# Two-layer graph network on one core: message table by parts of 512 nodes, late loads moved, and a rearranged gap between its edge stages

**Trace summary.** The page is one execution under the profiler, slowest core; times in us unless marked ns, Lnnn a source line. Parts: engine busy times, 40 slices in busy tenths (PEclk is TensorE's granted clock), DMA queues, the critical chain, the costliest instruction groups (busy, mean ns, idle before and its releaser), DMA issues.

```text
span 1534.3 us, 39888 instructions
## 1 busy us (share of the span) xinstructions
PE 1282.5 (84%) x13438; PEld 750.4 (49%) x13438; DVE 945.4 (62%) x2528; ACT 568.8 (37%) x1858; POOL 956.0 (62%) x1004
## 2 busy tenths in 40 slices
PE   3578788878888887788888989898889889876999
PEld 1245555555455555554344444444444445433567
DVE  5555656553445554545567776776776776768783
ACT  3233433333333433332334544454445433233510
POOL 0677777777777777750777777777777777730000
PEclk9698998989899999989989999999999999997999
DMA  7332333333332333325333343334333334320001
GB/s 231 104 89 69 82 76 81 75 82 82 83 76 76 110 83 110 76 55 199 113 111 109 110 115 112 113 113 113 113 112 112 114 111 114 113 85 0 1 18 37
DMA packets 80157, 144.88 MB, mean 94 GB/s; under 512 B 25531, under 2 KB 34267, under 8 KB 79449
## 3 DMA queue, kind: packets, MB, share of 16 engines
q0 software_dynamic: 40000, 81.98, 20.2%
q1 hardware_dynamic: 39960, 60.38, 13.1%
HBM read 136.04 MB, written 6.24 MB: 93 GB/s over the span
## 4 chain that ended last, share of the span: by engine, by line
PE 42%; POOL 16%; issue 15%; DVE 14%; DMA 6%; ACT 4%; DVEq 2%; SPq 0%; POOLq 0%; PEldq 0%; ACTq 0%; PEld 0%
POOL ring L459 14%; PE ps L1115 6%; PE ps L1088 5%; PE ps L1101 5%; DMA ring<-mtab,src 4%; DVE arena L1591 4%; PE ps L877 4%; PE ps L1271 4%; PE ps L1262 4%; POOL arena L470 3%; PE ps L1137 2%; PE ps L893 2%; DVE arena L1589 2%; ACT wfT L662 2%; PE ps L1124 2%
## 5 line engine op out<-in xcount | busy, mean ns | idle before, releaser
L470 POOL DMA_INDIRECT arena<-utab,src x500 | 475.1, 950 | 208.2 <-issue 142.4
L459 POOL DMA_INDIRECT ring<-mtab,src x500 | 480.7, 961 | 196.5 <-issue 187.4
L1448 DVE TENSOR_TENSOR arena<-ps,ring 128x1024 f32<-128x1024 f32 x125 | 153.0, 1224 | 232.3 <-PE ps L877 225.3
L1591 DVE TENSOR_TENSOR arena<-ps,arena 128x768 f32<-128x768 f32 x250 | 226.4, 947 | 0.0
L650 ACT ACTIVATE arena<-ps 128x512 f32<-128x512 f32 x195 | 117.4, 602 | 265.7 <-PE ps L1088 258.3
L1101 PE MATMUL ps<-arena 64*128 64x256 f32 x1008 | 144.3, 405 | 72.6 <-DVE arena L1591 71.9
L1115 PE MATMUL ps<-arena 128*8 128x128 f32 (+1 forms) x4000 | 172.6, 317 | 0.0
L1101 PEld LDWEIGHTS ps<-arena 64*128 64x128 f32 x1008 | 88.1, 187 | 142.7 <-issue 101.3
L877 PE MATMUL ps<-arena,ring 128*64 128x128 f32 x2000 | 153.9, 302 | 0.0
L1115 PEld LDWEIGHTS ps<-arena 128*8 128x8 f32 x4000 | 100.4, 93 | 85.7 <-issue 59.0
L1589 DVE TENSOR_TENSOR arena<-ps,arena 128x512 f32<-128x512 f32 x125 | 86.4, 691 | 87.6 <-issue 45.8
(11 more groups left out here) (251 smaller groups left out, 1796.8 us busy)
## 6 DMA issues: line engine op xcount, KB each, us to landing
arena<-in_eaT SPq DMA_DIRECT2D x125, 256.0 KB
ring<-mtab,src POOLq DMA_INDIRECT x500
arena<-utab,src POOLq DMA_INDIRECT x500
arena<-in_rbf SPq DMA_DIRECT2D x132, 32.0 KB
utab<-arena SPq DMA_DIRECT2D x4, 512.0 KB, 3.8
ring<-in_fw SPq DMA_DIRECT2D x2, 1024.0 KB, 7.0
XT<-in_xT SPq DMA_DIRECT2D x2, 1000.0 KB
out<-XT SPq DMA_DIRECT2D x15, 128.0 KB, 1.7
```

The costliest lines, as they stand in the source:

```text
L459: pool.indirect_dma_start(MR[:, n % 4, k, 0:H], None, mtab, bass.IndirectOffsetOnAxis(ap=src[:, 4 * n + k:4 * n + k + 1], axis=0)).then_in ...
L470: pool.indirect_dma_start(G1[:, n % NSLOT, k, :], None, utab, bass.IndirectOffsetOnAxis(ap=src[:, 4 * n + k:4 * n + k + 1], axis=0)).then_ ...
L1448: dve.tensor_tensor(RM[:, n % 2, :, :, :], ps[:, 1, 0:P].rearrange("p (t q) -> p t q", t=4).unsqueeze(3).broadcast_to([P, 4, KH, WIN]), SW ...
L1591: return dve.tensor_tensor(q[:, :, 3 * part - 2:3 * part + 1, :], tp[:, :, part + 1:part + 2, :].broadcast_to([P, 4, 3, H]), x[:, :, 1:4, ...
```

**Timings so far.**

| | before |
|---|---|
| median of three runs | 1533.91 us |
| profiled execution, its own time | 1536.12 us |
| its span in the trace | 1534.3 us |
| TensorE busy | 1282.5 us (84%) |
| VectorE busy | 945.4 us (62%) |
| ScalarE busy | 568.8 us (37%) |
| GpSimd busy | 956.0 us (62%) |
| first gather of the first stage starts | 44.88 us |
| last gather of the first stage starts | 676.69 us |
| first gather of the second stage starts | 729.13 us |
| first radial layer starts | 730.95 us |
| granted clock, 700 to 720 us | 0.83 of full speed |
| granted clock, 800 to 1300 us | 0.96 of full speed |

**Reference program.**

```python
xn  = layernorm(x)
msg = relu(bn(relu(bn(xn))[src] @ w1 + b1))              # 64 channels per edge
kern = (relu(edge_attr_128 @ kw1 + kb1) @ kw2 + kb2).reshape(-1, 65, 64)
upd = segment_sum((einsum('ejk,ek->ej', kern[:, 1:], msg) + kern[:, 0]) * ew, dst)
x   = x + bn(relu(bn(upd)) @ w2 + b2) + mix0(xn)         # mix0: linear attention and an MLP
x   = x + layernorm(x) @ weight.T + bias
xn  = layernorm(x)
up  = [xn0 @ W_up0, xn1 @ W_up1]                         # 256 channels per node
tpw = silu(silu(silu(edge_attr_16 @ M1) @ M2) @ M3) @ M4 # the radial layers
m   = products(tpw, up[src], edge_attr_4)
x   = x + node_update(segment_sum(m, dst), xn) + mix1(xn)
x   = x + top_half_mlp(x)
```

**Patch.** The node rows `x` are loaded first, in four parts, and the statistics, the normalizing, the table's rows and its store go by these parts of 512 nodes; ScalarE reads the relu from PSUM, and makes the copy `YT` after it. The reduction of the edge targets comes after the normalizing. Weights that the loop needs later are loaded behind the last store of the table (`s_xt`), and the transposed input `XT` inside the loop, with an added VectorE pass for its sum. In the gap, the radial layers no longer wait for the store of `utab`, ScalarE's queue issues that store, clearing and centring move into or ahead of the chunk, and the products that nobody reads are spread differently. Moves of tiles, semaphore declarations and the order of the second stage's weight loads are left out here.

```diff
+            def ldx(c, a, b):
+                ld(ROW[:, a:b, :], A["x"][a * P:b * P, :].rearrange("(t p) d -> p t d", p=P), f"s_x{c}")
+            ldx(0, 0, 4)
+            ld(bnt_, A["bnv"], "s_bnl")
+            ldx(1, 4, 8)
+            ldx(2, 8, 12)
+            ldx(3, 12, NT - 1)
+            sp.wait_ge(S["s_zero"], 1)
+            ld(ROW[0:LAST, NT - 1, :], A["x"][(NT - 1) * P:N, :], "s_x3")
+            ld(w1g.rearrange("p k h -> p (k h)"), A["w1g"], "s_id")
+            ld(ident, A["ident"], "s_id")
+            ld(ones, A["ones"], "s_id")
             ld(drI, A["dst_r"], "s_idx")
             ld(dstI, A["dst_l"], "s_idx")
-            sp.wait_ge(S["s_zero"], 1)
-            for c, (a, b) in enumerate(((0, 4), (4, 8), (8, NT - 1))):
-                ld(ROW[:, a:b, :], A["x"][a * P:b * P, :].rearrange("(t p) d -> p t d", p=P), f"s_x{c}")
-            ld(ROW[0:LAST, NT - 1, :], A["x"][(NT - 1) * P:N, :], "s_x2")
-            ld(bnt_, A["bnv"], "s_bnl")
-            ld(ident, A["ident"], "s_const")
+            ld(src[:, :], A["src_l"], "s_const")
             ld(iota8, A["iota8"], "s_const")
-            sp.wait_ge(S["s_zero"], 2)
-            ld(ones, A["ones"], "s_const")
-            ld(src[:, :], A["src_l"], "s_const")
             ld(ewt[:, :], A["ew"], "s_const")
             ld(mask32, A["mask32"], "s_const")
-            ld(w1g.rearrange("p k h -> p (k h)"), A["w1g"], "s_const")
             for d_, n_ in ((kw1, "kw1"), (kb1c, "kb1c"), (idd, "idd"), (w2g, "w2g"), (wV[0:CH, :], "wV"),
                            (bq, "bq"), (b1c, "b1c"), (b2c, "b2c"), (bfc, "bfc"), (boc, "boc"),
                            (l1v.rearrange("p v c -> p (v c)"), "l1v"), (brc, "brc"), (fb1, "fb1"),
-                           (bkvr, "bkvr"), (gkv, "gkv"), (bkv, "bkv"),
-                           (wkv.rearrange("p k c -> p (k c)"), "wkv"), (wqT.rearrange("p k c -> p (k c)"), "wqT"),
+                           (bkvr, "bkvr"),
+                           (wkv.rearrange("p k c -> p (k c)"), "wkv"), (W2S.rearrange("p q j -> p (q j)"), "W2S")):
+                ld(d_, A[n_], "s_w0")
+            def store_messages(c):
+                sp.wait_ge(S["s_mrow"], c + 1)
+                sp.dma_start(mtab[4 * c * P:4 * (c + 1) * P, :].rearrange("(t p) h -> p t h", p=P),
+                             MROW[:, 4 * c:4 * c + 4, :]).then_inc(S["s_mtab"], 16)
+            sp.wait_ge(S["s_span"], 1)
+            sp.dma_start(lod.rearrange("(p q) -> p q", q=4), lohi[0:125, 0:4]).then_inc(S["s_lod"], 16)
+            for c in range(2):
+                store_messages(c)
+            sp.wait_ge(S["s_lod"], 16)
+            sp.dma_start(LO[:, :], lod.rearrange("(a n) -> a n", a=1).broadcast_to([P, ET])).then_inc(S["s_lo"], 16)
+            for c in range(2, 4):
+                store_messages(c)
+            for d_, n_ in ((gkv, "gkv"), (bkv, "bkv"), (wqT.rearrange("p k c -> p (k c)"), "wqT"),
                            (w1m.rearrange("p k c -> p (k c)"), "w1m"), (w1p.rearrange("p k c -> p (k c)"), "w1p"),
                            (bu.rearrange("p k c -> p (k c)"), "bu"),
-                           (w2m.rearrange("p k c -> p (k c)"), "w2m"), (W2S.rearrange("p q j -> p (q j)"), "W2S"),
+                           (w2m.rearrange("p k c -> p (k c)"), "w2m"),
                            (wfT.rearrange("p k c -> p (k c)"), "wfT")):
-                ld(d_, A[n_], "s_w0")
-            for k in range(2):
-                ld(XT[:, k, 0:N], A["xT"][k * P:(k + 1) * P, :], "s_w0")
-            sp.wait_ge(S["s_span"], 1)
-            sp.dma_start(lod.rearrange("(p q) -> p q", q=4), lohi[0:125, 0:4]).then_inc(S["s_lod"], 16)
-            sp.wait_ge(S["s_lod"], 16)
-            sp.dma_start(LO[:, :], lod.rearrange("(a n) -> a n", a=1).broadcast_to([P, ET])).then_inc(S["s_lo"], 16)
-            sp.wait_ge(S["s_mrow"], 2)
-            sp.dma_start(mtab.rearrange("(t p) h -> p t h", p=P), MROW).then_inc(S["s_mtab"], 16)
+                ld(d_, A[n_], "s_xt")
...
+            sp.wait_ge(S["s_lt"], 8)
             with sp.Fori(0, npass) as j:
                 for n in range(QT + 12):
+                    if n == 8:
+                        for k in range(2):
+                            sp.dma_start(XT[:, k, 0:N], A["xT"][k * P:(k + 1) * P, :]).then_inc(S["s_xt"], 16)
...
-            store_up(npass * CQ, CQ)
-            sp.wait_ge(S["s_utab"], npass * (16 * CQ) + 16)
-            sp.sem_inc(S["s_step"], 1)
-            sp.wait_ge(S["s_yt"], UT)
...
+            pool.wait_ge(S["s_const"], 16 * NLOAD["s_const"])
+            pool.wait_ge(S["s_mtab"], 64)
...
-            rows_and_std(0)
-            act.wait_ge(S["s_bn"], 1)
+            def root(c):
+                act.wait_ge(lnvar[0], c + 1)
+                act.activation(std[:, 4 * c:4 * c + 4], var[:, 4 * c:4 * c + 4], ACT.Sqrt).then_inc(lnstd[0], 1)
             def message(c):
...
                 act.activation(MT[:, 512 * c:512 * c + 512], ps[0:H, 4 + c, :], ACT.Relu, bias=bnb[0:H, 2:3],
                                scale=bns[0:H, 2:3]).then_inc(S["s_mt"], 1)
+            act.wait_ge(S["s_bnvar"], 1)
+            act.activation(bns, bnt, ACT.Sqrt).then_inc(S["s_bnstd"], 1)
+            root(0)
+            root(1)
+            act.wait_ge(S["s_bn"], 1)
             for c in range(4):
                 for k in range(2):
                     act.wait_ge(colT[0], 2 * c + k + 1)
-                    act.activation(YT[:, k, 512 * c:512 * c + 512], ps[:, 2 * c % 4 + k, :], ACT.Copy).then_inc(col[0], 1)
-                for k in range(2):
-                    act.wait_ge(col[0], 2 * c + k + 1)
-                    act.activation(LT[:, k, 512 * c:512 * c + 512], YT[:, k, 512 * c:512 * c + 512], ACT.Relu,
+                    act.activation(LT[:, k, 512 * c:512 * c + 512], ps[:, 2 * c % 4 + k, :], ACT.Relu,
                                    bias=bnb[:, k:k + 1], scale=bns[:, k:k + 1]).then_inc(S["s_lt"], 1)
+                if c < 2:
+                    root(c + 2)
                 if c:
                     message(c - 1)
-            message(3)
+                if c == 3:
+                    message(3)
+                for k in range(2):
+                    act.activation(YT[:, k, 512 * c:512 * c + 512], ps[:, 2 * c % 4 + k, :],
+                                   ACT.Copy).then_inc(col[0], 1)
             act.sem_inc(S["s_relu"], 1)
             act.sem_inc(S["s_rc"], 1)
...
                         outer(j, n)
                 act.wait_ge(S["s_xnd"], (j + 1) * (16 * CQ))
+            act.wait_ge(S["s_moe"], npass * 8)
+            act.sem_inc(S["s_step"], 1)
+            act.memzero(acc1[:, 1:NA, :]).then_inc(S["s_acc1"], 1)
             for s in range(22):
                 chunk(npass * CQ, CQ, s)
+            act.wait_ge(S["s_upr"], npass * (2 * CQ) + 2)
+            act.sem_inc(S["s_step"], 1)
+            act.dma_start(utab[QN * CQ:NPAD, :].rearrange("(t p) h -> p t h", p=P),
+                          YC.rearrange("p (t d) -> p t d", d=D)).then_inc(S["s_utab"], 16)
...
+            def message_rows(c):
+                pe.wait_ge(S["s_mt"], c + 1)
+                for t in range(4):
+                    n = 4 * c + t
+                    tr = pe.transpose(ps[:, 4 + c, t * H:(t + 1) * H], MT[:, n * P:(n + 1) * P], ident[0:H, 0:H])
+                tr.then_inc(S["s_mtr"], 1)
+            pe.wait_ge(S["s_id"], 48)
             for c in range(4):
                 for k in range(2):
                     pe.wait_ge(lny[0], 4 * c + 4)
...
                         tr = pe.transpose(ps[:, 2 * c % 4 + k, t * P:(t + 1) * P], YROW[:, 4 * c + t, k * P:(k + 1) * P],
                                           ident)
                     tr.then_inc(colT[0], 1)
+                if c >= 2:
+                    message_rows(c - 2)
                 if c:
                     message(c - 1)
-            pe.wait_ge(S["s_npass"], 1)
+            message_rows(2)
+            pe.wait_ge(S["s_span"], 1)
+            pe.wait_ge(S["s_late"], 1)
+            pe.wait_ge(S["s_mrow"], 2)
+            for v in range(2):
+                tr = pe.transpose(ps[0:1, 5, v * P:v * P + 125], span[0:125, 2 * v:2 * v + 1], ident[0:125, 0:125])
+            tr.then_inc(S["s_span"], 1)
             message(3)
-            for i in range(2):
-                pe.wait_ge(S["s_mt"], 2 * i + 2)
-                for t in range(8):
-                    n = 8 * i + t
-                    tr = pe.transpose(ps[:, i, t * H:(t + 1) * H], MT[:, n * P:(n + 1) * P], ident[0:H, 0:H])
-                tr.then_inc(S["s_mtr"], 1)
+            message_rows(3)
             pe.wait_ge(S["s_w0"], 16 * NLOAD["s_w0"])
-            pe.wait_ge(S["s_mrow"], 2)
+            pe.wait_ge(col[0], 8)
+            pe.wait_ge(S["s_mrow"], 4)
...
+            pe.sem_inc(S["s_mlp"], 9)
             for s in range(22):
                 chunk(npass * CQ, CQ, s)
                 if s in (4, 13):
-                    spin(5, 256)
-            spin(7)
+                    spin(6, 256)
```

(136 more changed lines are left out.)

7 lines of the change are left out of this document (removed).

**After the run.** New time over old: 0.9909, so faster.

The changed kernel takes 1521.65 us, the median of six runs (1517.19 to 1523.32). The kernel before takes 1535.85 us over the six runs beside it. The ratio is 0.9909 with a 95% interval of 0.9889 to 0.9928, so the change is worth 11 to 17 us of 1535.85, about 14.

What follows compares the result with a forecast made beforehand. GpSimd's 500 back-to-back gathers in each edge stage were taken to set the time, through the two first gathers. Gains of 6 + 0.5 + 2 + 1.3, about 10 us, gave 1523 us, with 1513 to 1532 in 8 of 10 cases.

Steps and rivals of the forecast that it cites:

- 6 us at the first gather: Start of the first edge stage: first gather at 37 to 39 us, 6 to 8 us gained, less 1 us; counted as 6.
- 0.5 us at the second table's store: Gap between the edge stages: GpSimd is released by the table store, not the radial layers, so only about 0.5 us gained.
- 2 us of later stalls: Second edge stage: earlier radial weights spare GpSimd some 2 us of later stalls.
- 1.3 us by the clock: Gap: extra unread products may hold TensorE's clock; up to 2.6 us to be had, half counted.
- The frame: Both edge stages: GpSimd issues 500 gathers back to back, so the time moves with the two first gathers.
- the overlap of the parts: Start: parts of 512 nodes let statistics, transposes and ScalarE overlap; within the 6 to 8 us at the first gather.
- 4.14 us for the store: Start, ahead of the first gather: the table's last store stays on the way, with its 4.14 us.
- The 1 us taken back for the late loads: First edge stage: late loads queue ahead of the first edge-attribute loads; four-step buffers hide most, 1 us deducted.
- The strongest way to the other side: First edge stage: loads and first gathers meet in queues, the gain goes, 1540 us; slower by over 1%: 0.06.
- the added unread products hold the clock: Gap: eight products took 6.42 us, four of the same width 1.92 at the start; up to 2.6 us to be had.
- the radial layers don't govern GpSimd: Gap: layers start about 7 us earlier, but the table store releases GpSimd; only about 0.5 us gained there.
- the forecast weights, near 735 us: Gap: radial layers start right after the chunk, so first radial weights come near 735 instead of 740.54 us.

**Why the prediction was right on the whole and wrong in its terms.**

The forecast was 1523 us, 10 us less than 1533, from 6 us at the first gather (7 less 1 taken back), 0.5 us at the second table's store, 2 us of later stalls and 1.3 us by the clock. Measured were 1521.65 us against 1535.85. The frame held: in both stages the 500 gathers that GpSimd issues back to back set the pace, so the time follows their two first gathers. From first to last gather the first stage took 631.81 us before and 631.08 after, the second 630.81 and 633.27. The terms were mis-sized, and their errors partly cancelled: the first gather came 11.25 us earlier in place of 6, the gap was shorter by 5.62 us in place of 1.8, and the second stage took 2.46 us more in place of 2 less. That the forecast time lies within 2 us of the measured one is in part luck.

**The main cause is the first gather, 11.25 us earlier (44.88 to 33.63 us), and most of that is the order of the first loads.** The step that failed is the size of this term: the forecast had 37 to 39 us. It named the node rows that come first in the queue, but counted the overlap of the parts and put no number on the wait ahead of it. In the kernel before the batch-norm vector was queued behind the edge targets and all node rows, and landed 6.66 us after its issue, at 12.72 us; VectorE needed it ahead of its first statistics, at 14.11 us. Second in the queue it lands 3.62 us after its issue, and the statistics start at 6.27 us. With the edge targets ahead of the rows and the vector behind them again, and all else as changed, the first gather came at 41.33 us and the kernel took 1527.79 us. So the order is worth 7.70 us at the first gather, and 6.1 us in the time by the medians (7.8 by the ratios to the kernel before). The Trainium skill, page "DMA: Bandwidth & Descriptors", section "Queues, rings and completion order", says "On each SDMA engine descriptors are consumed in ring order", though a later one may finish its write first; the two landings, 6.66 us behind the rows and 3.62 us ahead of most of them, agree with the order.

The wait that the trace of the kernel before shows is smaller than this gain: VectorE reduced the edge targets until 10.14 us and then waited 2.61 us for the vector. With that reduction behind the normalizing and the old order of the loads it waited 8.71 us. So the new order pays in full only together with the moved reduction; the order alone, in the kernel before, was not tried.

**The other changes of the start gave 3.55 us, the parts of 512 nodes among them.** That is what was left with the old order of the loads (44.88 against 41.33 us). From the first statistics to the last copy of the table only 1.3 us are saved (25.5 to 24.2). The chain of waits shows why. VectorE's statistics and normalizing stand on it for longer, until 18.58 us (12.3 us), where only 8.7 us did before, up to 22.80 us; behind them TensorE's transposes and products take 11.9 us, where mostly ScalarE took 16.9. Another 2.1 us come behind the last copy: the forecast kept 4.14 us for the store, but the last store is a quarter and landed in 1.9 us, and from the copy's end to the gather it is 3.11 instead of 5.23 us.

**The 1 us taken back for the late loads was not lost.** TensorE waited for the first edge attributes until 40.55 us, 6.92 us behind the first gather; in the kernel before it had them at 44.86 us, as early as the first gather. But no two gathers at the beginning of the first stage start more than 1.60 us apart (3.35 us before), so the buffers for four steps hid this wait. The strongest way to the other side, that loads and gathers meet in the queues until the whole gain is gone, did not occur.

**The gap gave 5.62 us by the two profiles where 1.8 were counted, and not for the reason given.** Of these, 1.83 us lie ahead of the chunk, where TensorE's granted clock was 0.75 before and 1.00 after. They are not the work of the rearranged gap: with the whole gap put back this part was 16.62 us, at a clock of 1.00, against 16.77 in the changed kernel and 18.60 before. What comes back with the whole gap is 3.62 us of the distance (50.44 against 46.82), and the kernel then took 1525.30 us, 3.65 us more by the medians, with intervals of the ratios that overlap.

The step that failed is that the added unread products hold the clock. The eight feed-forward products did fall from 6.42 to 3.70 us. But with the old unread products put back alone they still took 3.70 us, and the kernel 1522.44 us; with the whole gap put back and the new ones kept, a half-clock stretch came all the same, on other products, and the kernel took 1521.80 us. All four profiles with the new products have 3.70 us for the eight, and of the four with the old ones two, so they may help, but they don't decide. Over the eight kernels the part from the chunk to the last copy of the table was between 25.80 and 28.74 us long, and most of that difference is where a half-clock stretch fell and on which products (the eight alone make 2.72 of the 2.93 us saved). What sets its place stays open.

About 0.9 us of the gap are the release of GpSimd (5.10 to 4.24 us from the last copy of the table to the gather). The forecast had GpSimd released by the table's store. In the kernel before the store had landed at 726.95 us, but VectorE cleared and copied until 728.17 us, and it let the gather go at 729.13. With that work moved into or ahead of the chunk the gather came 1.0 us behind the landing. The store by ScalarE's queue gave nothing by these rows: it was issued 0.02 us behind the last copy of the table before and 0.10 after, and landed in 2.9 and 3.1 us.

**That the radial layers don't govern GpSimd was right.** Held again until the table is stored, the kernel took 1520.50 us. The early layers start 4.94 us ahead of the gather, but the second waits for ScalarE, which still has the table's copies, the store's issue and a table load of 1.28 us to do: 706.59 to 710.28 us. Then TensorE ran at 0.56 of its clock from 711 to 720 us, after it had idled 2.40 us ahead of that second layer. Six layers took 13.75 us to the first weights, against 9.59 held. So the forecast weights, near 735 us, came at 720.34, but 8.81 us behind the first gather, where the kernel before had 11.41.

**The 2 us of later stalls were not saved.** The early layers did remove the wait at the thirteenth gather of the second stage, 1.32 us before and 0.30 after, which is the usual pause between two gathers (with the layers alone held again it was 1.51 us):

```profile
745.15 0.94 POOL L470 DMA_INDIRECT arena<-utab,src  x1 [1.32 <-DVE arena L1591]
```

```profile
726.54 0.95 POOL L483 DMA_INDIRECT arena<-utab,src  x1 [0.30 <-issue]
```

But others grew: ahead of the forty-first gather from 0.73 to 1.64 us, ahead of the 330th from 0.96 to 2.14. So the stage took 2.46 us more from first to last gather. In the eight profiles of this case it took 629.71 to 635.16 us; 499 steps of 1.25 us would be 623.75. Many of these waits come about 24 gathers apart; what makes them was not tried.

**What to carry to other kernels.**

Where one engine issues at a fixed pace, look for what holds its first issue, and begin with what the first instruction of the way there waits for: here the order of the first loads was worth 7.70 us at the first gather, and all other changes of the start together 3.55. A wait that the trace shows (2.61 us here) can be less than its cause costs, when the engine fills the time with work that could stand later. Cut a store as well as the work ahead of it; only its last part stands on the path. Don't count an engine's low clock in one product as a saving of the change: whether the stretch falls there differed here between kernels that differ little.

**What the runs showed of the hardware.**

- The pace of the gathers doesn't depend on the size of the row: 0.96 us busy and 0.30 idle with 256 bytes a row, 0.95 and 0.30 with 1 KB, in all eight kernels. The busy time is not the landing. In the kernel before, a gather that is busy from 671.70 us for 0.94 us stands in the chain of waits with

```profile
671.70 3.94 DMA ring<-mtab,src
```

  and so landed 3.0 us after its row ends. The Trainium skill, page "Perfetto Trace Analysis", section "DMA Instruction — SWDGE (GPSIMD)", says that the end which the profiler shows is that of writing the descriptors, not of moving the data; this row agrees.
- TensorE's half-clock stretches moved between kernels that differ little: on the feed-forward products in the kernel before (0.59 from 707 to 714 us), on transposes with the old unread products put back (0.79 from 684 to 692), behind the chunk in the changed kernel (0.56 from 711 to 720). The same eight products took 3.70 or over 6 us.
